# Row sums of an attention kernel: eight key tiles joined by five GpSimd additions and two adding DMAs

## The chip, the cores and the metric

The kernel runs on one core of a Trainium2 chip. A core has TensorE (PE, matrix products; its weight loads are listed as PEld), VectorE (DVE), ScalarE (ACT), GpSimd (POOL) and SyncE (SP), which work through their own instruction lists and meet at semaphores, and 16 DMA engines that all queues share. The metric is the device time of one execution in microseconds (us), the median of several runs.

## What is computed

A layer norm, an attention layer with 16 heads, a residual, then a dense layer with a two-expert LoRA, a layer norm and a residual, for 4 batches of 1024 rows of 512. The change concerns the softmax in the middle:

```python
scores = jnp.einsum('bhqd,bhkd->bhqk', q, k) * scale
probs = jax.nn.softmax(scores, axis=-1)
out = jnp.einsum('bhqk,bhkd->bhqd', probs, v)
```

The kernel computes exp(scores - maximum), multiplies it by v, and divides by the row sums only afterwards. So it needs, for each query and head, the sum of the exponentials over 1024 keys.

## The kernel before

Three stages follow one another: the projections of q, k and v (to about 320 us of the span), attention (to about 1190), and the output projection with the dense layer.

Attention goes through 16 units (`UNITS`), a unit being one batch and four heads (`HG`). A unit has 16 steps (`ESTEPS`): two halves of 512 queries, each with 8 key tiles (`KT`) of 128 keys. In a step s PE computes the four heads' scores of the next tile (L1020), two tiles of the running maxima of the next unit (L594), and the product of the step's exponentials with v (`weighted`, L1030). ScalarE takes the exponentials (L947) into one of six slots of `probs`; a tile's slot is used again six steps later, when `slot_free` has waited for all readers of the old tile. VectorE reduces the maxima (L609), which it must do before PE can write their two buffers again.

The sum over the key tiles of a half is made in three ways. GpSimd adds tiles 0 to 5 into `acc_p` by five additions (L918). A DMA that adds in flight (`end_acc`, L900, issued by GpSimd) adds tile 6 onto tile 7 in `probs`. PE multiplies ones with that tile (L1054) and with `acc_p` (L1058), four products each, one for each head, which adds up the 128 keys of a tile. This happens in step `SUM0` = 11 for the first half and in step `SUM1` = 3 of the next unit for the second. ScalarE copies the sums to `den` (L958).

SyncE (SP) issues the other DMAs from one queue in program order. In a unit u: the outputs of the half before (L828); then, once step 2 of the unit is done, six loads of q and k of unit u + 2 (`mx.load`, L575) and one of v (L824), 512 KB each; the sums of unit u - 1 (L833), which go to memory and come back spread over the partitions as `a_den_c` (L847); the outputs of the first half; the reciprocals that VectorE makes of `a_den_c` in step 10 (L988, stored by L852); and the rows of maxima of unit u + 1 (L580, L582), which PE needs in step 15. PE needs the loads of unit u + 2 in step 12.

In the last unit there are no maxima left. SP there starts the next stage (`start_ffn`, L854): weights, and x, o and reciprocals of the first four tiles. VectorE splits the weights into a high and a low part (L706, L708) and makes the first outputs. The sums of the last unit have their own rule (`BY_PE_LAST`), which the change leaves as it is.

## Time and profile before

| | us |
|---|---|
| median of 3 runs | 1458.35 (1458.24 to 1462.69) |
| the profiled execution, its own time | 1458.66 |
| its span | 1456.8 |
| PE busy | 1408.2 |
| GpSimd busy | 955.1 |
| VectorE busy | 972.2 |
| ScalarE busy | 795.1 |

The span is what the profiler saw between the first and the last instruction; 1.9 us lie around it. All times in the rows below count from the start of the span.

### The profile page before, as it was taken

The numbers are of one execution on the slowest core, as the hardware profiler recorded it, in microseconds if no ns is written. First come the engines' busy times: TensorE is split into PE (matmuls) and PEld (weight loads), VectorE is DVE, ScalarE is ACT, GpSimd is POOL, SyncE is SP. The second block draws the span as 40 slices with busy tenths as digits, with TensorE's granted clock in tenths as the row PEclk, the third lists the DMA queues.
The fourth block names the chain that finished last, engine by engine and source line by source line (L and its number), as shares of the span: only waits on it lengthen the run. The fifth ranks groups of instructions, "written<-read, shape, count | busy, mean of one in ns | idle before, by whom it ended". The sixth has DMA issues, their size and how long they took to land.

```text
span 1456.8 us, 24078 instructions
## 1 busy us (share of the span) xinstructions
PE 1408.2 (97%) x7360; PEld 876.5 (60%) x7360; DVE 972.2 (67%) x1588; ACT 795.1 (55%) x1444; POOL 955.1 (66%) x416
## 2 busy tenths in 40 slices
PE   6999999989999999999999999999999799999996
PEld 5887888864455545545454545545444258888885
DVE  5444434777777777776777777777774548788885
ACT  5323223115677676676776766767667554444442
POOL 0000000007898998989989889899898558888884
PEclk9999999989999999999999999999999899999999
DMA  7477454745347437536635644743712523444531
GB/s 274 157 196 262 174 184 147 202 137 119 82 96 175 101 84 168 122 80 149 139 86 127 149 96 106 170 97 84 175 39 75 146 74 109 123 133 127 127 110 45
DMA packets 120621, 191.05 MB, mean 131 GB/s; under 512 B 15716, under 2 KB 66532, under 8 KB 116708
## 3 DMA queue, kind: packets, MB, share of 16 engines
q1 hardware_dynamic: 116232, 158.79, 39.3%
q0 software_dynamic: 4320, 31.46, 10.9%
q8 instruction: 29, 0.48, 0.1%
q14 instruction: 40, 0.33, 0.1%
HBM read 98.92 MB, written 59.24 MB: 109 GB/s over the span
## 4 chain that ended last, share of the span: by engine, by line
PE 57%; POOL 11%; issue 5%; DVE 2%; DMA 2%; ACT 1%; POOLq 0%; SPq 0%; DVEq 0%
PE a_s L1020 18%; PE a_o L1030 17%; PE m_pm L594 15%; POOL f_on L1285 2%; POOL s_o_lo L1292 2%; POOL f_z L1302 2%; PE a_s L1058 2%; PE a_s L1054 2%; POOL f_x L1298 2%; POOL f_ln_a_rstd L1276 1%; DMA a_probs<-a_probs 1%; PE m_pm L1020 1%; DVE m_nmax L609 1%; PE a_s L77 1%; POOL f_ln_f_rstd L1276 0%
## 5 line engine op out<-in xcount | busy, mean ns | idle before, releaser
L609 DVE TENSOR_REDUCE m_nmax<-m_pm 128x1 f32<-128x1024 f32 x512 | 602.9, 1218 | 211.4 <-PE m_pm L594 209.2
L947 ACT ACTIVATE a_probs<-a_s 128x512 f32<-128x512 f32 x960 | 524.1, 598 | 195.0 <-PE a_s L1020 177.1
L918 POOL TENSOR_TENSOR a_acc_p<-a_acc_p,a_probs 128x2048 f32<-128x2048 f32 x124 | 570.9, 4604 | 19.7 <-ACT a_probs L947 8.4
L1020 PE MATMUL a_s<-m_q,m_k 98*128 98x512 f32 x960 | 368.2, 425 | 6.3 <-DVE a_ones L1006 4.3
L594 PE MATMUL m_pm<-m_k,m_q 96*128 96x512 f32 x1024 | 325.3, 400 | 3.0 <-DVE m_nmax L609 3.0
L1020 PEld LDWEIGHTS a_s<-m_q,m_k 98*128 98x128 f32 x960 | 181.1, 189 | 242.1 <-ACT a_probs L947 178.6
L1030 PE MATMUL a_o<-a_probs,a_vs 128*32 128x512 f32 x2048 | 273.6, 606 | 0.7 <-ACT a_probs L947 0.5
L918 POOL TENSOR_TENSOR a_acc_p<-a_probs 128x2048 f32<-128x2048 f32 x32 | 146.3, 4572 | 173.6 <-ACT a_probs L947 173.6
L594 PEld LDWEIGHTS m_pm<-m_k,m_q 96*128 96x128 f32 x1024 | 192.0, 190 | 44.2 <-DVE m_nmax L609 6.6
L241 POOL TENSOR_TENSOR q_rstd<-q_veps,q_mhalf 128x4 f32<-128x4 f32 x8 | 8.1, 1014 | 229.2 <-DVE q_veps L316 229.2
L77 PE MATMUL q_pp<-q_xT_hi,q_w_hi 128*128 128x512 f32 x256 | 104.2, 407 | 1.4 <-DVE q_xT_lo L324 1.4
L77 PE MATMUL q_pp<-q_xT_hi,q_w_lo 128*128 128x512 f32 x256 | 102.0, 398 | 0.0
L77 PE MATMUL q_pp<-q_xT_lo,q_w_hi 128*128 128x512 f32 x256 | 101.9, 398 | 0.0
L260 ACT ACTIVATE q_o_hi<-q_pp,q_bias 128x512 fp32r<-128x512 f32 x64 | 42.3, 683 | 107.3 <-PE q_pp L77 96.0
L330 DVE SCALAR_TENSOR_TENSOR q_o_lo<-q_pp,q_bias,q_o_hi 128x512 fp32r<-128x512 f32 x64 | 46.7, 749 | 79.3 <-ACT q_o_hi L260 78.9
L1030 PEld LDWEIGHTS a_o<-a_probs,a_vs 128*32 128x32 f32 x2048 | 40.3, 108 | 94.7 <-ACT a_probs L947 80.8
L1351 ACT CAST s_xT_hi<-m_pm 128x512 fp32r<-128x512 f32 x32 | 18.8, 588 | 82.3 <-PE m_pm L1547 82.2
L336 DVE TENSOR_TENSOR q_o_v<-q_pp,q_bv 128x512 f32<-128x512 f32 x32 | 22.1, 691 | 51.4 <-PE q_pp L77 51.4
L77 PEld LDWEIGHTS q_pp<-q_xT_hi,q_w_hi 128*128 128x128 f32 x256 | 48.7, 190 | 12.6 <-DVE q_xT_lo L324 1.8
L77 PEld LDWEIGHTS q_pp<-q_xT_hi,q_w_lo 128*128 128x128 f32 x256 | 48.6, 190 | 11.9
L77 PEld LDWEIGHTS q_pp<-q_xT_lo,q_w_hi 128*128 128x128 f32 x256 | 48.9, 191 | 10.8
L958 ACT COPY a_den<-a_s 128x512 f32<-128x512 f32 x32 | 18.8, 586 | 64.0 <-PE a_s L1058 64.0
(137 smaller groups left out, 1896.3 us busy)
## 6 DMA issues: line engine op xcount, KB each, us to landing
a_probs<-a_probs POOLq DMA_DIRECT2D x30, 1024.0 KB, 7.3
qk_hi<-q_o_hi SPq DMA_DIRECT2D x64, 256.0 KB, 2.4
qk_lo<-q_o_lo SPq DMA_DIRECT2D x64, 256.0 KB, 2.4
m_q<-qk_hi SPq DMA_DIRECT2D x32, 512.0 KB, 7.3
m_k<-qk_hi SPq DMA_DIRECT2D x32, 512.0 KB, 14.0
v_d<-q_o_v SPq DMA_DIRECT2D x32, 256.0 KB, 2.3
m_q<-qk_lo SPq DMA_DIRECT2D x16, 512.0 KB, 9.2
m_k<-qk_lo SPq DMA_DIRECT2D x16, 512.0 KB, 13.0
```

The costliest lines, as they stand in the source:

```text
L77: last = nc.tensor.matmul(out, w, x, start=start and k == 0 and j == 0, stop=stop and k == n - 1 and j == 2)
L260: nc.scalar.activation(o_hi[:, s], pp[:, s], ACT.Identity, bias=bias[:, m // G, m % G:m % G + 1], scale=1.0).then_inc(hi_done, 1)
L330: nc.vector.scalar_tensor_tensor(o_lo[:, s], pp[:, s], bias[:, m // G, m % G:m % G + 1], f32(o_hi[:, s]), ALU.add, ALU.subtract).then_inc( ...
L594: last = self.nc.tensor.matmul(self.pm[:, buf, keys], self.q[r][0:3 * DH, h, qt * P:(qt + 1) * P], self.k[r][0:3 * DH, h, keys], start=Tru ...
L609: self.nc.vector.tensor_reduce(self.nmax[:, r, m:m + 1], self.pm[:, m % 2], AX.X, ALU.max, negate=True).then_inc(self.taken[m % 2], 1)
L918: nc.gpsimd.tensor_tensor(acc_p[:, h], before, probs[:, (ESTEPS * r + s) % SLOTS], ALU.add).then_inc(padd_done, 1)
L947: nc.scalar.activation(probs[:, (ESTEPS * r + s) % SLOTS, h], score_bank(u, s, h), ACT.Exp, scale=SCALE).then_inc(s_taken, 1)
L1020: nc.tensor.matmul(score_bank(u, s, h), mx.k[r][0:STACK, h, kt * P:(kt + 1) * P], mx.q[r][0:STACK, h, half * QH:(half + 1) * QH], start=Tr ...
L1030: last = nc.tensor.matmul(po[rows_h, :], vs[:, r, kt, rows_h], probs[:, (ESTEPS * r + s) % SLOTS, h], start=kt == 0, stop=kt == KT - 1)
L1054: nc.tensor.matmul(pd[head * DH:(head + 1) * DH, :], ones[:, :], tile[:, head], start=n == 0, stop=False)
L1058: last = nc.tensor.matmul(pd[head * DH:(head + 1) * DH, :], ones[:, :], acc_p[:, h, head], start=False, stop=True)
L1285: nc.gpsimd.tensor_tensor(on[:, q], ot[:, q], rec[:, q], ALU.mult).then_inc(on_done, 1)
```

## The change

GpSimd still makes five additions in a half, in another order: tile 0 + tile 1 into `acc_p` (`first_pair`), tile 2 + tile 4 into a second accumulator `acc_b`, `acc_b` + tile 5, `acc_b` + tile 7, and, in the following half, `acc_p` + `acc_b` (`join`). Two adding DMAs put tiles 3 and 6 onto `acc_p`, the second one only after the first has landed. PE is left with one group of ones-products over `acc_p` a half, in steps 14 and 6. `acc_b` lies in the memory of `f_on`, which the last unit uses.

SP's loads of unit u + 2 are cut into three groups, each behind an adding DMA: four loads behind the last DMA of unit u - 1, two behind the first of unit u, v behind the second of unit u. v has a semaphore of its own. In unit 14, which loads no further unit, SP issues the weights, x, o and reciprocals for the next stage, and in unit 15 the smaller rest of them.

```diff
-BY_DMA, BY_PE_LAST = (6, 7), (3, 5, 6, 7)
+BY_PE_LAST, BY_POOL_LAST = (3, 5, 6, 7), (0, 1, 2, 4)
-SUM0, SUM0_LAST, SUM1 = 11, 10, 3
+SUM0, SUM0_LAST, SUM1 = 14, 10, 6
+RECIPROCALS = 10
...
+            def load_first_tiles(u):
+
+                sp.wait_ge(pv_done, ESTEPS * u + LOAD_AFTER)
                 ffn.load_weights(sp)
...
+            def load_gates(u):
+
+                sp.wait_ge(pv_done, ESTEPS * u)
+                sp.wait_ge(acc_ended, dma_added(u - 1, 1, 6))
+                ffn.load_gates(sp)
...
                 if exists(u - 1):
+                    store_outputs(u - 1, 1)
                     if is_last(u):
-                        start_ffn(u)
-                    store_outputs(u - 1, 1)
+                        load_gates(u)
+                    elif not exists(u + 2):
+                        load_first_tiles(u)
                     if exists(u + 2):
                         sp.wait_ge(pv_done, ESTEPS * u + LOAD_AFTER)
-                        mx.load(sp, u + 2, (r + 2) % RING, qk_hi, qk_lo)
-                        load_v(u + 2, (r + 2) % RING)
+                        sp.wait_ge(acc_ended, dma_added(u - 1, 1, 6))
+                        mx.load(sp, u + 2, (r + 2) % RING, qk_hi, qk_lo, (0, 1, 2, 3))
+                        sp.wait_ge(acc_ended, dma_added(u, 0, 3))
+                        mx.load(sp, u + 2, (r + 2) % RING, qk_hi, qk_lo, (4, 5))
                     store_sums(u - 1, 1)
                     spread_sums(u - 1)
                 store_outputs(u, 0)
                 if exists(u - 1):
                     store_reciprocals(u - 1)
+                    if exists(u + 2):
+                        sp.wait_ge(acc_ended, dma_added(u, 0, 6))
+                        load_v(u + 2, (r + 2) % RING)
...
+            def join(u, h):
+
+                wait(pool, padd_done, pool_done(u, h, "7"))
+                pool.wait_ge(acc_ended, dma_added(u, h, 6))
+                add(acc_p[:, h], acc_p[:, h], acc_b[:, :])
+
+            def add_tile_by_dma(u, r, h, kt):
+
+                exponentials(u, h, kt)
+                pool.wait_ge(padd_done, pool_done(u, h, "0+1"))
+                if kt == 6:
+                    pool.wait_ge(acc_ended, dma_added(u, h, 3))
                 pool.sem_inc(acc_ready, 1)
...
+                pool.dma_start(acc_p[:, h], slot(r, h, kt), accum_op=ALU.add).then_inc(acc_ended, DMA)
...
+            def half(u, r, h):
+
+                first_pair(u, r, h)
+                if h == 1:
+                    join(u, 0)
+                elif exists(u - 1):
+                    join(u - 1, 1)
+                add_tile_by_dma(u, r, h, 3)
+                second_pair(u, r, h)
+                add_to_second(u, r, h, 5, "2+4")
+                add_tile_by_dma(u, r, h, 6)
+                add_to_second(u, r, h, 7, "5")
...
-                    if s == SUM1 + 7 and exists(u - 1):
+                    if s == RECIPROCALS and exists(u - 1):
                         reciprocals(u - 1)
                     if is_last(u) and s == 1:
+                        dve.wait_ge(pv_done, ESTEPS * u)
                         ffn.split_weights(dve)
-                        dve.wait_ge(s_done, sum_use(u - 1, 1))
+                        dve.wait_ge(padd_done, joined(u - 1, 1))
...
-                alone = [] if is_last(u) else [probs[:, (ESTEPS * r + KT * h + BY_DMA[1]) % SLOTS]]
-                if not is_last(u):
-                    pe.wait_ge(acc_ended, DMA * (2 * u + h + 1))
-                for n, tile in enumerate(alone):
-                    for head in range(HG):
-                        nc.tensor.matmul(pd[head * DH:(head + 1) * DH, :], ones[:, :], tile[:, head],
-                                         start=n == 0, stop=False)
-                pe.wait_ge(padd_done, added(u, h, (BY_POOL_LAST if is_last(u) else BY_POOL)[-1]))
+                if is_last(u):
+                    pe.wait_ge(padd_done, pool_done_last(h, BY_POOL_LAST[-1]))
+                else:
+                    pe.wait_ge(padd_done, joined(u, h))
```

GpSimd's list, the second half of unit 14 and the start of unit 15, before (`a_s_taken` counts exponentials that are done, `a_padd_done` additions, `a_acc_ended` landed adding DMAs, `a_pv_done` steps of the product with v):

```order
L918 TENSOR_TENSOR a_acc_p<-a_probs 128x2048 [waits a_s_done,a_s_taken]
L918 TENSOR_TENSOR a_acc_p<-a_acc_p,a_probs 128x2048 [waits a_padd_done,a_s_taken] x4
L900 DMA a_probs<-a_probs 128x2048 [waits a_pv_done]
L918 TENSOR_TENSOR a_acc_p<-a_probs 128x2048 [waits a_s_done,a_s_taken]
L918 TENSOR_TENSOR a_acc_p<-a_acc_p,a_probs 128x2048 [waits a_padd_done,a_s_taken] x2
```

The same place after the change, with the second half of unit 14 and the first additions of unit 15:

```order
L939 TENSOR_TENSOR a_acc_p<-a_probs 128x2048 [waits a_s_done,a_s_taken]
L939 TENSOR_TENSOR a_acc_p<-a_acc_p,a_acc_b 128x2048 [waits a_acc_ended,a_padd_done]
L961 DMA a_acc_p<-a_probs 128x2048 [waits a_s_taken,a_padd_done]
L939 TENSOR_TENSOR a_acc_b<-a_probs 128x2048 [waits a_padd_done,a_s_taken]
L939 TENSOR_TENSOR a_acc_b<-a_acc_b,a_probs 128x2048 [waits a_padd_done,a_s_taken]
L961 DMA a_acc_p<-a_probs 128x2048 [waits a_acc_ended,a_s_taken,a_padd_done]
L939 TENSOR_TENSOR a_acc_b<-a_acc_b,a_probs 128x2048 [waits a_padd_done,a_s_taken]
L939 TENSOR_TENSOR a_acc_p<-a_probs 128x2048 [waits a_s_done,a_s_taken]
L939 TENSOR_TENSOR a_acc_p<-a_acc_p,a_acc_b 128x2048 [waits a_acc_ended,a_padd_done]
```

The one DMA at a half's end has become two between the additions, and an addition that waits for a landed DMA, the join of the half before, stands second.

SP's list in unit 13, the last that loads q, k and v, before:

```order
L575 DMA m_q<-qk_hi 32x4x1024 [waits a_pv_done]
L575 DMA m_q<-qk_hi 32x4x1024
L575 DMA m_q<-qk_lo 32x4x1024
L575 DMA m_k<-qk_hi 32x4x1024
L575 DMA m_k<-qk_lo 32x4x1024
L575 DMA m_k<-qk_hi 32x4x1024
L824 DMA a_vs<-v_d 128x1024
L833 DMA den_d<-a_den 4x512 [waits a_s_taken]
L847 DMA a_den_c<-den_d 128x32 [waits s_den_out1,s_den_out0]
L828 DMA o_d<-a_po_sb 128x512 [waits a_po_taken]
L852 DMA rec_d<-a_rec_c 128x32 [waits a_rec_done]
```

And after:

```order
L593 DMA m_q<-qk_hi 32x4x1024 [waits a_acc_ended,a_pv_done]
L593 DMA m_q<-qk_hi 32x4x1024
L593 DMA m_q<-qk_lo 32x4x1024
L593 DMA m_k<-qk_hi 32x4x1024
L593 DMA m_k<-qk_lo 32x4x1024 [waits a_acc_ended]
L593 DMA m_k<-qk_hi 32x4x1024
L856 DMA den_d<-a_den 4x512 [waits a_s_taken]
L870 DMA a_den_c<-den_d 128x32 [waits s_den_out1,s_den_out0]
L851 DMA o_d<-a_po_sb 128x512 [waits a_po_taken]
L875 DMA rec_d<-a_rec_c 128x32 [waits a_rec_done]
L847 DMA a_vs<-v_d 128x1024 [waits a_acc_ended]
```

The fifth load now waits for an adding DMA, the store of the sums stands behind it, and the load of v has moved behind the reciprocals.

## Rows read from the trace of the kernel before

**Rows 1.** The page, part 1: busy time and share of the span by engine

```profile
PE 1408.2 (97%) x7360; PEld 876.5 (60%) x7360; DVE 972.2 (67%) x1588; ACT 795.1 (55%) x1444; POOL 955.1 (66%) x416
```

**Rows 2.** Busy time by stretch, sum and mean of three units (549.20 to 707.27 us)

```profile
sum 158.10, PE 158.10 PEld 79.16 DVE 115.26 ACT 110.47 POOL 142.33; mean PE 52.70 PEld 26.39 DVE 38.42 ACT 36.82 POOL 47.44
```

**Rows 3.** Chain of work, 600 to 720 us: start, us, engine, tile, line, pieces

```profile
605.06 1.00 PE a_o L1030 x8
...
608.12 1.00 PE a_o L1030 x8
609.11 0.86 PE a_s L1054 x8
609.97 0.86 PE a_s L1058 x8
612.88 0.99 PE a_o L1030 x8
```

**Rows 4.** Line L1054: count, ns min/median/max, first and last start, shapes

```profile
L1054 PE MATMUL a_s<-a_probs,a_ones x240: 592/592/1064, 371.4 to 1143.4; 128*32 128x512 f32 x120
```

**Rows 5.** PE's waits, 380 to 1180 us: us in total, times, longest

```profile
PE a_s L1054 <- DMA a_probs<-a_probs: 10.8, 1, 10.8
```

**Rows 6.** Timeline of PE, last unit: start, us, instruction, count, [idle before, releaser]

```profile
1142.57 1.93 PE L1054 MATMUL a_s<-a_probs,a_ones 128*32 128x512 f32 x8 [10.82 <-DMA a_probs<-a_probs]
...
1145.90 0.73 PE L1020 MATMUL m_pm<-m_q,m_k 98*128 98x512 f32 x2
```

**Rows 7.** Busy time by stretch, last unit; the number before the last two is the clock

```profile
1142.00:1144.00 2.00, 1.43 (x8) 0.46 (x12) 1.90 (x4) 1.09 (x2) 0.00 (x0) 0.50 1.01 246
```

**Rows 8.** Timeline of GpSimd, 600 to 760 us

```profile
601.87 4.58 POOL L918 TENSOR_TENSOR a_acc_p<-a_probs 128x2048 f32<-128x2048 f32 x1 [2.50 <-ACT a_probs L947]
606.52 18.61 POOL L918 TENSOR_TENSOR a_acc_p<-a_acc_p,a_probs 128x2048 f32<-128x2048 f32 x4
625.07 0.88 POOL L900 DMA_DIRECT2D a_probs<-a_probs  x1
628.05 4.58 POOL L918 TENSOR_TENSOR a_acc_p<-a_probs 128x2048 f32<-128x2048 f32 x1 [2.10 <-ACT a_probs L947]
...
654.57 4.57 POOL L918 TENSOR_TENSOR a_acc_p<-a_probs 128x2048 f32<-128x2048 f32 x1 [2.47 <-ACT a_probs L947]
```

**Rows 9.** Tile a_probs: additions, DMA issues (ns min/median/max), landing of the adding DMAs

```profile
L918 POOL TENSOR_TENSOR a_acc_p<-a_acc_p,a_probs x124: 4569/4591/6368, 336.1 to 1171.9; 128x2048 f32<-128x2048 f32 x124
...
L900 POOL DMA_DIRECT2D a_probs<-a_probs x30: 851/870/1282, 356.7 to 1129.5; - x30
...
DMA to landing us min/median/max: 6.9/7.3/12.9
```

**Rows 10.** DMA, 600 to 655 us: GB/s in 40 slices of 1.375 us

```profile
GB/s 238 191 191 155 268 203 206 223 217 226 212 203 220 212 203 223 0 13 189 191 191 191 191 0 0 18 0 0 0 0 12 18 0 0 0 0 0 191 191 191
```

**Rows 11.** Timeline of SP, 600 to 660 us: start, us to issue, line, DMA

```profile
603.23 1.22 SPq L575 DMA_DIRECT2D m_q<-qk_hi  x2
...
611.64 0.62 SPq L833 DMA_DIRECT2D den_d<-a_den  x1
622.50 0.36 SPq L847 DMA_DIRECT2D a_den_c<-den_d  x1
```

**Rows 12.** SP's waits, whole span: us in total, times, longest

```profile
SPq L846 <- DMA den_d<-a_den: 130.7, 15, 10.0
```

**Rows 13.** DMA issues: count, KB each, median us to landing

```profile
a_den_c<-den_d SPq DMA_DIRECT2D x15, 16.0 KB, 1.7
```

**Rows 14.** Timeline of VectorE around step 10, 628 to 645 us

```profile
633.17 1.23 DVE L609 TENSOR_REDUCE m_nmax<-m_pm 128x1 f32<-128x1024 f32 x1 [0.70 <-PE m_pm L594]
634.31 0.34 DVE L988 RECIPROCAL a_rec_c<-a_den_c 128x32 f32<-128x32 f32 x1
```

**Rows 15.** Timeline of SP, last unit: first and last issues of `start_ffn`

```profile
1123.70 0.40 SPq L684 DMA_DIRECT2D s_w_raw<-wT  x1
...
1146.58 1.91 SPq L697 DMA_DIRECT2D s_rec<-rec_d  x4
```

## What the change was predicted to do

> **What bounds the kernel now.** I read the page first. TensorE (PE) is busy 97% of the span, while VectorE, ScalarE and GpSimd each stand at 55 to 67% [rows 1]. So in the attention stage work taken off PE shortens the time, and work put on another engine costs nothing until that engine's own loop is as long as PE's. The loop is one unit. GpSimd's first addition of a unit starts at 601.87 and that of the next at 654.57 [rows 8], so a unit repeats in 52.70 us; over three units the table by stretches has PE busy for all 52.70, GpSimd for 47.4, VectorE for 38.4 and ScalarE for 36.8 of them [rows 2]. A half unit is therefore 26.35 us. GpSimd is nearest to it, so the two questions are what PE loses and whether GpSimd, SyncE and the transfers still fit into the shorter loop.
>
> Second, the chain of work inside a unit shows what a sum costs PE: an ordinary step is 3.06 us from one weighted product to the next, the step with a sum 4.76 us, and the sum is two pieces of 0.86 us, the ones-product over tile 7 (L1054) and the one over the accumulator (L1058) [rows 3]. Third, PE's waits: through all of attention it waits almost only once, 10.8 us for an adding DMA [rows 5]. The timeline places the end of that wait at 1142.57 us, in the last unit, where the loads for the next stage run beside that DMA; after the wait the two ones-products take 3.33 us (1142.57 to 1145.90) instead of 1.72 [rows 6], at a granted clock of 0.50, the lower level of 1.2 GHz, after PE had stood idle [rows 7].
>
> **What the change removes.** L1054 goes: 30 groups (240 records at 8 a group [rows 4]) of 0.86 us on the chain [rows 3], 25.8 us. Every unit should then repeat in 52.70 - 1.72 = 50.98 us and a half in 25.49. Secondly, the last adding DMA of unit 14 is joined at step 6 of unit 15 rather than read at step 3, and most of the next stage's loads are issued a unit earlier. That aims at the 10.8 us wait and the 1.6 us at low clock behind it, 12.4 us.
>
> **What it adds on GpSimd.** Today a half takes five additions and one DMA issue: 4.58 us, then 18.61 us for four, then the issue, from 601.87 to 625.95 = 24.08 us, and after it 2.1 us idle until the next exponentials [rows 8]. The change keeps five additions (0+1, join, 2+4, +5, +7) and has two issues, so 24.08 + 0.87 = 24.95 us against 25.49. It fits with 0.54 us to spare if nothing in between waits. I laid the half out with zero at its first addition, the moment the exponentials of tile 1 are there; tile k's follow at 3.06(k-1), tile 7's 0.86 later for the sum. First pair 0 to 4.65; join to 9.3; first adding DMA issued at 9.2; 2+4 from 10.1 to 14.7 (tile 4 is there at 9.2); +5 to 19.35; second adding DMA at 19.3; +7 from 20.2 to 24.8 (tile 7 is there at 19.2). Then 0.7 us idle. The join of the other half ends at 25.5 + 9.3 = 34.8, and PE wants it in step 14 (or 6), after tile 6 of that half, at 25.5 + 15.3 = 40.8: 6 us of slack. ScalarE wants the slot of tile 2 back first, 5 us after 2+4 has ended. So lateness of GpSimd up to 5 us is hidden, but it is won back at only 0.54 us a half.
>
> **What it adds in transfers.** An adding DMA lands 6.9 us after its issue at best, 7.3 in the median and 12.9 at worst [rows 9], and alone it moves 191 GB/s (the slices of a steady 191), 5.5 us for its 1 MB [rows 10]. There will be 60 instead of 30. Loads of q, k and v move about 210 GB/s (the slices before) [rows 10], 2.5 us for 512 KB. The first group, four loads, is issued about 1.4 us after zero as now (603.23 against 601.87 [rows 8, 11]), perhaps 2 us as it also waits for the last DMA of the unit before (issued 6.2 before zero, landing 0.8 to 1.4 after it). It starts to move 2 us later and ends near 13.2. The first adding DMA of the unit, issued at 9.2, meets its last 2.5 us and lands near 18.4 to 19.1 rather than at 16.5. GpSimd asks for it at 19.3, so it does not wait. Then the second group (two loads, 5 us) and the second adding DMA (5.2 us) start to move together near 20.5; both are through by 30.4 to 31. PE needs the loaded tiles in step 12, near 34, so that is covered by 3 us; the join of the second half wants the adding DMA at 30.1, so at worst it waits 0.9 us.
>
> **Where a new wait can appear: the reciprocals.** The 8 KB store of the sums stands on the same queue as the loads and lands when what was queued ahead of it is through: today it is issued at 611.64 and the next step of its way, the load of a_den_c, at 622.50, and SyncE waits some 9 us there on the average of 15 units [rows 11, 12]. That load lands 1.7 us after issue [rows 13]. VectorE takes the reciprocal at 634.31, 10 us after that, with no wait before it [rows 14]. In the changed kernel the sums come three steps later, and the store is queued behind the second group. So it lands at 30.4 to 31.0 after zero, a_den_c is issued 0.2 later and is there at 32.3 to 32.9. The reciprocal keeps its step 10: 634.31 - 601.87 - 0.86 = 31.6. VectorE then waits 0.7 to 1.3 us with its next maxima queued behind it. VectorE is idle 0.70 us before each pair of maxima [rows 14] and the reciprocal takes 0.34 of that, so about 0.4 is free; the rest, 0.3 to 0.9 us, reaches PE, which waits for the buffers of the maxima and for the transposition in step 12. I take 0.5, in the lower half of this, since both ends count the two transfers as if they never overlapped; in 14 units that is 7 us, with bounds of 0 and (in the last rival below) 55.
>
> The Trainium skill, page "DMA: Bandwidth & Descriptors", section "Anatomy of one DMA — SWDGE (gpsimd) path", prices such a DMA at 2.0 us plus its bytes at 436 GB/s. For 1 MB that is an estimate of 4.4 us; the 30 of this trace took at least 6.9, so I do not use it; by it the store would land some 6 us earlier and the 7 us would fall away.
>
> **The last two units.** Weights, x and o for the first tiles (4 MB, 25 issues) now go out in unit 14 with no wait for the adding DMAs. Today the same stretch of issues lasts from 1123.70 to 1148.5 [rows 15], and the DMA beside it is the one that took 12.9. So the first adding DMA of unit 14 lands as late as 9.2 + 12.9 = 22.1, GpSimd is 2.8 us late, the second one lands late too, and the join comes some 5 us late, all but hidden by the slack above. The last unit's first additions run beside VectorE's splitting of weights, where one took 6.37 us [rows 9]. I leave 2.5 us for it; bounds 0 and the whole 12.4 that stood there.
>
> **The sum.** Against the profiled execution, 1458.66 us (span 1456.8; the median of the runs, 1458.35, is 0.3 lower): 1458.7 - 25.8 - 12.4 + 7 + 2.5 = 1430.
>
> **Rivals.**
> Free: both new terms are nothing and the time is 1458.7 - 38.2 = 1420.5. It needs the store of the sums to land by 30.1 instead of 30.4 or later, which is within what I can read; for it, too, speaks that packets of the two queues may overlap better than by the sum of both.
> GpSimd bound: if the two issues, or the longer list of semaphores before each instruction, cost 0.54 us more per half than I count, GpSimd sets the loop. At 1.4 us more a half is 26.35 again, the 25.8 us are gone and only the last unit's gain is left: 1458.7 - 12.4 = 1446. For it: one issue took 1.28 us where the median is 0.87 [rows 9] and the margin is 2%. Against it: additions follow one another within 0.07 us and hold 4.59 in the median [rows 8, 9], some of them with an adding DMA beside them.
> Slower: the adding DMAs of the half in which loads run land like the longest row. The first is then there at 22.1, the second group moves from 24, both end near 34, a_den_c is there at 36, VectorE waits 4.4 us and PE 3.9 of them. In 14 units 55 us: 1458.7 - 38.2 + 55 = 1476. It decides against the change from 38.2 / 14 = 2.7 us a unit, that is when the second group ends after 33. For it: the one DMA that ran beside a full queue of loads took 12.9. Against: those were loads in small rows, 25 of them, while the DMAs that met a single load or store stayed near 7.3. The Trainium skill, page "DMA: Bandwidth & Descriptors", section "Queues, rings and completion order", has each DMA engine take turns between its queues packet by packet. By that rule the adding DMA would not be held back until the loads are through; the row of 12.9 does not settle whether it was.
> That the change does not do what it says is excluded by the instructions' order: L1054 has no counterpart on PE.
>
> **Chances.** The forecast with a small wait (1423 to 1440) 0.55; free 0.18; GpSimd bound (1438 to 1450) 0.12; slower 0.10; between 1454 and 1463, which a measurement cannot tell from no change (0.3%), 0.05. Faster is thus 0.85, same 0.05, slower 0.10. The range for 8 in 10 goes from 1416, a little under the free case, to 1448.
>
> **What would show it.** Units repeating in 51.0 to 51.9 us instead of 52.70; one group of 0.86 us per sum on the chain; GpSimd idle under 1 us a half; VectorE's reciprocal with a wait of 0.7 to 1.3 us for a_den_c; the loads' second group landing near 31 after the unit's first addition; no wait of PE over 3 us in the last two units. I am wrong if GpSimd shows no idle time and PE waits for its additions, if an adding DMA beside loads lands after 10 us as a rule, or if the wait for the reciprocals is over 2.5 us.

## The result, and the profile after

The changed kernel takes 1449.39 us (median of 20 runs, 1444.58 to 1459.37) against 1459.59 us (1456.30 to 1462.69) for the kernel before, run beside it: a ratio of 0.9932, 95% interval 0.9919 to 0.9945. It is faster by 10 us, where 28.7 were forecast, and lies 1.4 us above the upper end of the range. The profiled execution took 1452.73 us (span 1450.9), 3.3 above its median; what is read from it is set against the profiled execution before (1458.66).

**What came as forecast.** The page of the changed kernel, its parts 1 and 3 (queue: packets, MB, share):

```profile
PE 1395.1 (96%) x7120; PEld 875.1 (60%) x7120; DVE 997.7 (69%) x1588; ACT 797.2 (55%) x1444; POOL 981.2 (68%) x446
...
q0 software_dynamic: 8640, 62.92, 21.3%
q8 instruction: 56, 0.92, 0.3%
```

Against [rows 1], PE has 240 matmuls less and GpSimd 30 DMA issues more; q0, the adding DMAs' queue, moves twice its bytes. The last line, q8, counts packets of instructions on their way to PE (e1_pad and e2_before_pad below lengthen PE's list alone, and of the two instruction queues only q8 changes by more than one packet). It is not among the rows before; the page of the kernel before has 29 packets there.

The chain of work in a unit, which answers to [rows 3] (start, us, engine, tile, line, pieces):

```profile
611.44 1.00 PE a_o L1120 x8
...
614.50 1.00 PE a_o L1120 x8
615.50 0.86 PE a_s L1144 x8
...
618.42 1.00 PE a_o L1120 x8
```

An ordinary step is 3.06 us as before, the step with a sum 3.92 instead of 4.76: one piece of 0.86 is gone. GpSimd's timeline, which answers to [rows 8]:

```profile
599.06 4.59 POOL L939 TENSOR_TENSOR a_acc_p<-a_probs 128x2048 f32<-128x2048 f32 x1 [1.07 <-ACT a_probs L1034]
603.59 4.62 POOL L939 TENSOR_TENSOR a_acc_p<-a_acc_p,a_acc_b 128x2048 f32<-128x2048 f32 x1
608.14 0.85 POOL L961 DMA_DIRECT2D a_acc_p<-a_probs  x1
608.75 4.87 POOL L939 TENSOR_TENSOR a_acc_b<-a_probs 128x2048 f32<-128x2048 f32 x1
...
624.41 4.59 POOL L939 TENSOR_TENSOR a_acc_p<-a_probs 128x2048 f32<-128x2048 f32 x1 [0.26 <-ACT a_probs L1034]
...
675.44 4.58 POOL L939 TENSOR_TENSOR a_acc_p<-a_probs 128x2048 f32<-128x2048 f32 x1 [0.64 <-ACT a_probs L1034]
```

From the second half of one unit to that of the next, 624.41 to 675.44, it is 51.03 us; 50.98 was forecast and 52.70 stood before.

**What did not.** PE's waits between 380 and 1180 us, the longest four, which answer to [rows 5]:

```profile
PE a_s L77 <- DVE s_o_lo L740: 11.5, 1, 11.5
PE a_o L1120 <- issue: 3.2, 2, 2.6
PE a_s L1108 <- ACT a_probs L1034: 2.9, 2, 2.7
PE a_s L1108 <- DMA m_q<-m_c_lo: 0.8, 3, 0.3
```

The wait of 10.8 us for an adding DMA is gone, and one of 11.5 us for VectorE has come. The second row is PE standing at the start of a pass of the loop over three units with nothing to wait for; the third is ScalarE late in unit 13. After the longer of the two stops of the second row, which ends at 543.39, PE runs at the lower clock, 0.50, for a while (busy time by stretch; the clock is the number before the last two):

```profile
544.00:546.00 2.00, 2.00 (x7) 0.96 (x4) 0.00 (x0) 0.31 (x1) 0.00 (x0) 0.50 0.02 7
```

The lengths of the units (from the first product with v of one to that of the next, PE's timeline; unit 15 to its last such product) say what each cost. Unit 0 is a unit of its own, the loop makes units 1 to 12 in four passes of three, and 13 to 15 follow it:

| kernel (runs below by label) | units 1 to 3 | 4 to 12 | 13 | 15 | packets on q8 | median, us |
|---|---|---|---|---|---|---|
| before | 158.2 | 474.6 | 54.0 | 58.0 | 29 | 1459.6 |
| changed | 154.4 | 469.2 | 55.5 | 59.2 | 56 | 1449.4 |
| e2_before_pad | 162.2 | 487.8 | 54.1 | 56.9 | 57 | 1481.3 |
| e1_pad | 155.3 | 459.5 | 57.9 | 57.4 | 29 | 1450.1 |
| e5_start | 156.4 | 459.5 | 57.9 | 59.0 | 29 | 1446.7 |
| e3_tiles | 156.4 | 464.8 | 52.1 | 47.9 | 57 | 1437.1 |
| e4_both | 154.9 | 459.5 | 57.8 | 47.9 | 29 | 1440.5 |
| e6_best | 156.6 | 459.5 | 59.1 | 47.9 | 29 | 1436.8 |
| e9_unit13 | 155.0 | 459.6 | 55.8 | 47.9 | 29 | 1433.1 |
| e10_dose | 155.4 | 460.7 | 52.7 | 48.0 | 29 | 1431.3 |
| e7_ungrouped | 157.1 | 478.4 | 53.3 | 58.4 | 56 | 1461.7 |
| e8b_extra | 153.9 | 465.4 | 52.3 | 59.3 | 56 | 1444.5 |

Two products of 0.86 us less in each of units 1 to 14 and one in unit 0 should have made units 0 to 14 shorter by 24.9 us; the two profiles show 799.4 and 789.6, 9.8 less. Of the missing 15.1 us, 8.2 lie in units 4, 7 and 10, the first of each pass after the first (56.3, 52.8 and 52.5 us, together 161.5, where three units of 52.82 less 1.72 would be 153.3), 3.3 in unit 13, and the rest mostly in small waits such as the last row above. In unit 4, which has the stop of 2.6 us, the stop is about half of the 5.2 us too many; the slower products behind it are the rest.

### The profile page after: what moved, and what is told of

Read it like the earlier page. It is cut to its first block, busy times and chain, and to the rows that moved or that the text cites. A ratio compares the mean times of both kernels' runs of the same rounds, so it can differ in the third digit from the quotient of the medians.

```text
span 1450.9 us, 23787 instructions
## 1 busy us (share of the span) xinstructions
PE 1395.1 (96%) x7120; PEld 875.1 (60%) x7120; DVE 997.7 (69%) x1588; ACT 797.2 (55%) x1444; POOL 981.2 (68%) x446
## 4 chain that ended last, share of the span: by engine, by line
PE 65%; DMA 5%; DVE 5%; issue 1%; POOL 0%; SPq 0%; ACT 0%; POOLq 0%; DVEq 0%; ACTq 0%
PE a_s L1108 17%; PE a_o L1120 15%; PE m_pm L612 14%; PE a_s L77 9%; PE a_o L77 4%; PE m_pm L77 3%; DMA m_q<-m_c_lo 2%; DMA a_acc_p<-a_probs 1%; PE a_s L1144 1%; DVE s_w_lo L728 1%; DMA den_d<-a_den 1%; DVE m_nmax L627 1%; PE m_pm L1633 1%; DMA a_den_c<-den_d 1%; DVE s_ag L728 0%
## 5 line engine op out<-in xcount | busy, mean ns | idle before, releaser
L939 POOL TENSOR_TENSOR a_acc_b<-a_acc_b,a_probs 128x2048 f32<-128x2048 f32 x60 | 283.0, 4717 | 4.4 <-ACT a_probs L1034 1.5
L1120 PE MATMUL a_o<-a_probs,a_vs 128*32 128x512 f32 x2048 | 277.1, 607 | 3.4 <-issue 3.2
L939 POOL TENSOR_TENSOR a_acc_b<-a_probs 128x2048 f32<-128x2048 f32 x30 | 146.3, 4878 | 3.6 <-ACT a_probs L1034 3.6
L939 POOL TENSOR_TENSOR a_acc_p<-a_acc_p,a_acc_b 128x2048 f32<-128x2048 f32 x30 | 138.6, 4621 | 10.6 <-DMA a_acc_p<-a_probs 10.6
L77 PE MATMUL a_s<-wo_hi,s_o_hi 128*128 128x512 f32 x128 | 52.1, 407 | 11.5 <-DVE s_o_lo L740 11.5
L961 POOL DMA_DIRECT2D a_acc_p<-a_probs x60 | 53.4, 890 | 7.7 <-ACT a_probs L1034 5.7
```

What stands on the lines that cost most here:

```text
L77: last = nc.tensor.matmul(out, w, x, start=start and k == 0 and j == 0, stop=stop and k == n - 1 and j == 2)
L939: nc.gpsimd.tensor_tensor(out_, a, b, ALU.add).then_inc(padd_done, 1)
L961: pool.dma_start(acc_p[:, h], slot(r, h, kt), accum_op=ALU.add).then_inc(acc_ended, DMA)
L1120: last = nc.tensor.matmul(po[rows_h, :], vs[:, r, kt, rows_h], probs[:, (ESTEPS * r + s) % SLOTS, h], start=kt == 0, stop=kt == KT - 1)
```

## The experiments

Theory A: PE's list of instructions has come to lie so that the loop's body is fetched anew in every pass, and PE stands at the start of a pass until the fetch is through. Theory B: in the last unit VectorE's splitting of weights stands still while GpSimd adds. C, D, E and F are told where they are tested. The ratio is to the kernel before, run on the same chip at the same time (medians 1457.6 for the first four runs, 1458.7 for e5 to e7, 1457.8 for the others).

**e1_pad.**

```diff
             pe.wait_ge(mx.stack_in[0], STACKED)
+            for _ in range(128):
+                pe.wait_ge(ones_set, 1)
             units(pe, unit)
```

> The changed kernel with 64 more instructions ahead of PE's loop over the units (128 waits for a semaphore that is already there); the work of a unit is the same. Theory A: in the changed kernel PE's list is shorter by the ones-products, and the body of the loop over three units now lies so that PE's instructions are fetched anew in every pass (the instruction queue moved 56 packets in the whole execution instead of 29, some nine in every pass, where the kernel before moved none between 513 and 1019 us); at the start of a pass PE stands for want of instructions, and units 4, 7 and 10 take 56.3, 52.8 and 52.5 us instead of about 51.2. Moved by 64 instructions the body fits again: the instruction queue goes back to 29 to 31 packets, units 4, 7 and 10 take 51.0 to 51.6 us, and the median is 6 to 8 us under the changed kernel's 1449.4, so 1441 to 1443.5. Rival: the start of a pass is late because of the adding DMAs' doubled traffic, or by the order of the work; then the place of the list in memory changes nothing: units 4, 7, 10 as in the changed kernel and the time within 2 us of 1449.4.

1450.11 us, ratio 0.9942 (0.9922 to 0.9962). The mechanism is as theory A has it: 29 packets, units 4 to 12 in 459.5 us, 51.0 to 51.2 each. The time missed its expectation by 7 us, since that left out the price of the 64 instructions (the pages count 23851 and 23787). PE's groups by line, from 300 to 335 us, show it (busy, mean ns, then idle before and its causes):

```profile
L1108 PE MATMUL a_s<-m_q,m_k 98*128 98x512 f32 x8 | 5.1, 708 | 10.5 <-issue 6.2 <-DVE a_ones L1094 4.3
```

They held up the start of attention by 6.2 us (0.10 us each). A part of the rest went into unit 13, which grew to 57.9 us.

**e2_before_pad.** The same lines in the kernel before.

> The kernel before with the same 64 instructions ahead of PE's loop over the units; nothing else. It puts the suspected cost into a kernel that does not have it. Theory A: the loop's body now spans one piece of fetched instructions more, so every pass fetches anew: 50 to 60 packets of the instruction queue instead of 29, the first unit of each pass after the first longer than 52.7 by 1 to 5 us, and a time 5 to 9 us above the kernel before, 1464 to 1468. Rival (the fetches of the changed kernel come of something else in it, or cost nothing): 29 packets or, if more, units of 52.7 to 52.9, and a time within 2 us of the kernel before.

1481.33 us, ratio 1.0158 (1.0144 to 1.0171): slower by 24 us, of which some 6 are the instructions themselves, and more than the 5 to 9 expected. The kernel before, with no other change to its work, now fetches in every pass, and PE stands at the turn of the loop. Its timeline at the end of unit 3:

```profile
549.10 0.40 PE L1020 MATMUL a_s<-m_q,m_k 98*128 98x512 f32 x1
552.31 0.79 PE L1020 MATMUL a_s<-m_q,m_k 98*128 98x512 f32 x1 [2.81 <-issue]
```

The last step of a pass takes 7.02 and the first of the next 4.98 us instead of 3.06 and 3.07, 5.6 to 5.9 us more at each of three turns, of which 2.81 is the wait shown; after it PE's granted clock is 0.50 from 552 to 556 us, and the products take longer. The rival, that fetches cost nothing, is out.

**e3_tiles.** The first part also moves the two tiles' ones-products to PE.

```diff
-BY_PE_LAST, BY_POOL_LAST = (3, 5, 6, 7), (0, 1, 2, 4)
+BY_PE_LAST, BY_POOL_LAST = (2, 3, 4, 5, 6, 7), (0, 1)
...
-                for before, kt in ((1, 2), (2, 4)):
+                for before, kt in ():
```

> The changed kernel with one thing changed in the last unit: tiles 2 and 4 of its halves are summed by PE's ones-products instead of by GpSimd additions, so GpSimd makes one addition a half there instead of three. Theory B: in the changed kernel VectorE's splitting of the weights and of the first outputs stands still while GpSimd's additions follow one another without a gap (one subtraction took 20.5 us beside them, against 6.8 before, and casts 4.8 instead of 0.4), which makes PE wait 11.5 us in step 12 of the last unit. With GpSimd idle from the join on, the splits take under 3 us each, the wait of 11.5 us is under 1, PE has four more groups of ones-products of 0.86 us (3.4 us), and no stretch at the lower clock follows: 8 to 12 us under the changed kernel, 1437.5 to 1441.5. Rival: VectorE is slowed there by the transfers of the next stage's loads or by waiting for them; then the splits stay at 4 to 20 us, PE waits about as long, and the time is 1449 to 1453, the four groups more.

1437.08 us, ratio 0.9877 (0.9846 to 0.9909): 12 us under the changed kernel. Unit 15 takes 47.9 instead of 59.2 us, and PE no longer waits for VectorE there. The loads of the next stage are the same in both kernels, so the rival, that they slow VectorE, is out. VectorE in the changed kernel, last unit:

```profile
1113.56 20.48 DVE L728 TENSOR_TENSOR s_w_lo<-s_w_raw,s_w_hi 128x2048 fp32r<-128x2048 f32 x1
1133.96 4.81 DVE L726 CAST s_ag<-s_ag_raw 128x544 fp32r<-128x544 f32 x1
1138.81 4.99 DVE L728 TENSOR_TENSOR s_ag<-s_ag_raw,s_ag 128x544 fp32r<-128x544 f32 x1
...
1157.34 2.29 DVE L740 TENSOR_TENSOR s_o_lo<-f_on,s_o_hi 128x2048 fp32r<-128x2048 f32 x1
```

And in e3_tiles:

```profile
1106.73 15.93 DVE L728 TENSOR_TENSOR s_w_lo<-s_w_raw,s_w_hi 128x2048 fp32r<-128x2048 f32 x1
1122.59 0.43 DVE L726 CAST s_ag<-s_ag_raw 128x544 fp32r<-128x544 f32 x1
1123.05 0.72 DVE L728 TENSOR_TENSOR s_ag<-s_ag_raw,s_ag 128x544 fp32r<-128x544 f32 x1
...
1128.76 2.29 DVE L740 TENSOR_TENSOR s_o_lo<-f_on,s_o_hi 128x2048 fp32r<-128x2048 f32 x1
```

GpSimd in e3_tiles, the end of its back-to-back additions and its next one:

```profile
1115.91 4.59 POOL L939 TENSOR_TENSOR a_acc_p<-a_acc_p,a_acc_b 128x2048 f32<-128x2048 f32 x1
1132.61 4.58 POOL L939 TENSOR_TENSOR a_acc_p<-a_probs 128x2048 f32<-128x2048 f32 x1 [12.11 <-PE m_pm L1108]
```

The large subtraction, 128 x 2048, takes 2.29 us where nothing is beside it (s_o_lo). s_w_lo ends at 1122.66, 2.2 us after GpSimd's addition at 1120.50, and after that the small operations take 0.43 and 0.72 us instead of 4.81 and 4.99, about one addition each. In the changed kernel s_w_lo ends at 1134.04, 2.2 us after the addition that ends at 1131.88; GpSimd pauses 0.14 us there before its next addition, which then takes 6.45 us. So s_w_lo stood through several additions that follow without a gap, and ended one free duration after the first one behind which GpSimd paused. That s_w_lo would itself be short in e3_tiles was wrong: in both kernels it meets the additions of the unit before.

**e10_dose.** One of the two tiles back on GpSimd, on top of e9_unit13 below.

```diff
-BY_PE_LAST, BY_POOL_LAST = (2, 3, 4, 5, 6, 7), (0, 1)
+BY_PE_LAST, BY_POOL_LAST = (3, 4, 5, 6, 7), (0, 1, 2)
...
-                for before, kt in ():
+                for before, kt in ((1, 2),):
```

> The kernel of the run before (1433.1 us) with tile 2 of the last unit's halves back on GpSimd, so that it makes two additions a half there, between the changed kernel's three and the one of the runs with both tiles on PE. A dose between the two for theory B: while GpSimd's additions follow one another, VectorE's subtraction of the weights' low part (s_w_lo) stands, and ends 2.3 us after the first gap. With one more addition of 4.6 us behind the join of half 0, that gap comes 4.6 us later: s_w_lo takes 20.5 instead of 15.9 us, the last split (s_o_lo) ends 4.6 us later, near 1137.5, still before PE asks for it at 1147; PE has two groups of 0.86 us less: 1.7 us less in all, 1431 to 1432, hardly to be told from 1433.1. Rival (the subtraction takes about 16 to 20 us by itself, whatever GpSimd does): s_w_lo stays at 15.9 us and s_o_lo ends where it did, 1133.

1431.27 us, ratio 0.9823 (0.9808 to 0.9837), within the expectation; by the intervals the time cannot be told from that of e9_unit13. VectorE, last unit, the first row from e9_unit13 for comparison:

```profile
1108.64 15.93 DVE L732 TENSOR_TENSOR s_w_lo<-s_w_raw,s_w_hi 128x2048 fp32r<-128x2048 f32 x1
...
1104.03 20.46 DVE L732 TENSOR_TENSOR s_w_lo<-s_w_raw,s_w_hi 128x2048 fp32r<-128x2048 f32 x1
...
1129.25 5.46 DVE L742 CAST s_o_hi<-f_on 128x2048 fp32r<-128x2048 f32 x1
1134.82 6.49 DVE L744 TENSOR_TENSOR s_o_lo<-f_on,s_o_hi 128x2048 fp32r<-128x2048 f32 x1
```

GpSimd in the same stretch:

```profile
1117.75 4.58 POOL L944 TENSOR_TENSOR a_acc_p<-a_acc_p,a_probs 128x2048 f32<-128x2048 f32 x1
1129.04 4.59 POOL L944 TENSOR_TENSOR a_acc_p<-a_probs 128x2048 f32<-128x2048 f32 x1 [6.71 <-PE m_pm L1113]
1133.78 5.39 POOL L944 TENSOR_TENSOR a_acc_p<-a_acc_p,a_probs 128x2048 f32<-128x2048 f32 x1
```

s_w_lo takes 20.46 instead of 15.93 us, as forecast, and ends 2.2 us after the last addition (1122.33). One thing was missed: the second half's additions come earlier than reckoned and catch s_o_hi and s_o_lo, each of which again ends one free duration after the addition beside it (1134.71 after 1133.63, 1141.31 after 1139.17). PE waits 1.7 us for s_o_lo. The rival, that the subtraction is slow by itself, is out.

**e4_both.** The edits of e1_pad and e3_tiles.

> The changed kernel with both edits: 64 instructions more ahead of PE's loop, and tiles 2 and 4 of the last unit summed by PE. If theories A and B hold and add up: 1449.4 - 7 - 10 = 1432, between 1428 and 1435, close to what was forecast for the change itself. If only one of them holds: 1437 to 1443. If neither: 1449 to 1453. Two gains that overlap (the lateness in the last unit hiding a late start of a pass) are not expected, since one lies in units 4, 7, 10 and the other in unit 15.

1440.50 us, ratio 0.9885 (0.9871 to 0.9900). The time lies where the expectation had put the case that only one theory holds. The table decides: both mechanisms are there side by side (459.5 us for units 4 to 12, 47.9 for unit 15), and the time is 8 us above the expectation for both; the two costs that e1_pad had shown, the 6.2 us of the instructions and the longer unit 13, account for about that much.

**e5_start.** The 64 instructions where PE is idle.

```diff
+            pe.sem_inc(pad, 1)
+            for _ in range(128):
+                pe.wait_ge(pad, 1)
             pe.wait_ge(ident_loaded, DMA)
```

> The changed kernel with the 64 more instructions at the very start of PE's list, where PE has nothing to do for 10.5 us, instead of ahead of its loop over the units, where they took 6.2 us. Theory A (the place of the loop's body decides whether it is fetched anew in every pass): the instruction queue moves about 29 packets, units 4 to 12 take 51.0 to 51.2 us, attention starts where it does in the changed kernel, and the time is about 5 us under the first run with 64 instructions (1450.1), less what the late exponentials of unit 13 give or take: 1443 to 1446. Rival (the gain in units 4 to 12 was one profile's luck, or what the instructions cost comes back elsewhere): 1448 to 1451.

1446.70 us, ratio 0.9906 (0.9881 to 0.9931), 0.7 above the expected band and 1.3 below the rival's. Units 4 to 12 are at 459.5 us, within half a microsecond of 474.6 less nine times 1.72. The DMA queues between 515 and 1005 us no longer have a row for q8; the changed kernel has 28 packets there, e2_before_pad 27, the kernel before none:

```profile
q0 software_dynamic: 5536, 40.37, 40.4%
q1 hardware_dynamic: 16240, 40.41, 34.1%
q14 instruction: 15, 0.12, 0.1%
```

So theory A holds for the passes, but less than half of what they gained reached the end: unit 13 took 2.4 us more and units 1 to 3 2.0 us more than in the changed kernel, and the intervals of the two kernels overlap.

**e6_best.** The edits of e5_start and e3_tiles.

> The changed kernel with the 64 instructions at the start of PE's list and with tiles 2 and 4 of the last unit summed by PE. It is meant to be the fastest. If both theories hold: 6 us under the run that had both with the instructions ahead of the loop (1440.5), 1433 to 1435.5. If the place of the list matters no more than the kernel with the last unit's edit alone showed in its fastest runs: as that one, 1436 to 1438.

1436.82 us, ratio 0.9828 (0.9808 to 0.9847): in the band of the second expectation, 1436 to 1438, and by its median no better than e3_tiles (the ratio is lower, the intervals just meet). In the time, then, the place of the list shows no gain here. The gain of the passes is given back in unit 13, 59.1 us. There ScalarE stands without a cause that the trace names, in e6_best:

```profile
1023.10 2.20 ACT L1038 ACTIVATE a_probs<-a_s 128x512 f32<-128x512 f32 x4
1031.19 0.59 ACT L1044 COPY a_po_sb<-a_o 128x512 f32<-128x512 f32 x1 [5.90 <-issue]
```

The DMA queues in the first 4 us of that stop, 1025.3 to 1029.3 us, and no third row:

```profile
q1 hardware_dynamic: 245, 0.90, 101.3%
q0 software_dynamic: 6, 0.05, 5.9%
```

q1 holds SyncE's loads, the second group, issued at 1023.47. It fills all 16 engines. A packet on the other instruction queue (q14) is seen only in the next stretch, from 1029.3 on.

**e9_unit13.** e6_best with one wait less.

```diff
-                        sp.wait_ge(acc_ended, dma_added(u, 0, 3))
+                        if not (isinstance(u, int) and u == UNITS - 3):
+                            sp.wait_ge(acc_ended, dma_added(u, 0, 3))
```

> The fastest kernel so far (64 instructions at the start of PE's list, tiles 2 and 4 of the last unit summed by PE; 1436.8 us) with one wait taken away: in unit 13 alone, the first after the loop over the units, the second group of loads goes out with the first instead of behind the unit's first adding DMA. Theory E: ScalarE stands 5.9 us in step 7 of unit 13 because a packet of its instructions, which it needs there for the first time, comes only after the 1 MB of that group; with the group through before, the packet comes at once: ScalarE's stop under 2.5 us, unit 13 in 53 to 55 us instead of 59.1, 3 to 5 us less in all, 1432 to 1434. Price expected against it: the adding DMA behind all six loads lands up to 4 us later, as in the run with all loads ungrouped, where units 6, 9 and 12 took 54 to 56 us. Rival F: what ScalarE waits for is the end of the loop itself, or the adding DMA; then its stop stays at 5 to 6 us and the time within 2 us of 1436.8.

1433.06 us (1432.32 to 1434.38), ratio 0.9832 (0.9819 to 0.9846). ScalarE at the same place:

```profile
1024.00 2.20 ACT L1039 ACTIVATE a_probs<-a_s 128x512 f32<-128x512 f32 x4
1028.79 0.59 ACT L1045 COPY a_po_sb<-a_o 128x512 f32<-128x512 f32 x1 [2.60 <-issue]
```

The stop is 2.6 us instead of 5.9 (under 2.5 was expected), and unit 13 takes 55.8 instead of 59.1 (53 to 55 expected): F falls. Theory E is borne out by the other traces too. In all of them ScalarE stops at this place and goes on 1.1 to 1.5 us after the end of a q14 packet. The packet begins 0.3 us into the stop in the kernel before, whose loads have landed by then (a stop of 1.9 us in all), and in e3_tiles, which issues the second group only at that moment (1.7 us). It begins 1.8 us into it in the changed kernel, whose second group is issued 1.2 us before the stop (3.7 us), and 3.8 to 4.2 us into it in the four kernels (e1_pad, e4_both, e5_start, e6_best) that issue it 1.6 to 1.9 us before (5.7 to 5.9 us). The loads thus lengthen a stop that is there without them. In the time it is not shown: the median is 3.8 us lower, but the two ratios cannot be told apart.

**e7_ungrouped.** The changed kernel without the two waits that cut the loads of q and k into groups.

```diff
-                        sp.wait_ge(acc_ended, dma_added(u - 1, 1, 6))
                         mx.load(sp, u + 2, (r + 2) % RING, qk_hi, qk_lo, (0, 1, 2, 3))
-                        sp.wait_ge(acc_ended, dma_added(u, 0, 3))
                         mx.load(sp, u + 2, (r + 2) % RING, qk_hi, qk_lo, (4, 5))
```

> The changed kernel with the six loads of q and k issued together once step 2 is done, as in the kernel before, instead of in groups behind landed adding DMAs (v stays where the change put it). It tests the part of the prediction on the transfers. Theory C (loads beside an adding DMA hold it back, up to the 12.9 us of the slowest one before): the first adding DMA of a unit lands 10 to 13 us after its issue instead of 8.6, GpSimd or the second adding DMA waits, units take 51.5 to 53 us, up to 20 us more in all. Rival D (an adding DMA and loads get through side by side and there is slack): units stay at 51.0 to 51.2, SyncE's wait for the stored sums gets shorter, the time stays within 2 us of 1449.4. A second point: in unit 13 ScalarE stood 3.7 to 5.8 us for nothing that the trace shows, while the second group of loads moved and a packet of its instructions came late; with all loads through by then, theory E expects under 2 us there, 2 to 3 us gained; if that stall has nothing to do with the loads, it stays.

1461.73 us, ratio 1.0029 (1.0014 to 1.0045): 12 us above the changed kernel, more than its gain. The landing of all adding DMAs together, and the waits from 320 to 1190 us:

```profile
DMA to landing us min/median/max: 6.9/7.8/13.7
```

```profile
POOL a_acc_p L959 <- DMA a_acc_p<-a_probs: 33.4, 10, 4.1
...
ACT a_probs L1032 <- DMA a_acc_p<-a_probs: 18.9, 9, 3.1
...
PE a_s L1106 <- ACT a_probs L1032: 9.5, 8, 1.9
```

The median over all adding DMAs, 7.8 us, hides the effect (it is 8.6 in the changed kernel). Sorted by their place in a unit, the first adding DMA lands 13.2 us after its issue in the median, 9.5 in the changed kernel; the second 7.4, and 11.0 in the changed kernel, where the second group of loads moves beside it. Theory C holds, by a way of its own: the first adding DMA of a unit lands late, and ScalarE waits for the slot of tile 3, which that DMA still reads; PE waits for ScalarE. Units 3, 6, 9 and 12 take 54 to 56 us; why these more than their neighbours is open. ScalarE's stop in unit 13 was to fall under 2 us; it is 2.9, against 3.7 in the changed kernel.

**e8b_extra.** Two small GpSimd additions in a half, on a scratch tile. (One addition of 128 x 512 was meant at first; its tile did not fit into SBUF, so there is no time for it.)

```diff
                 first_pair(u, r, h)
+                for n in (1, 2):
+                    nc.gpsimd.tensor_tensor(extra[:, n], extra[:, 0], extra[:, 0], ALU.add)
```

> The changed kernel with two small GpSimd additions more in every half but those of the last unit, 128 x 128 on a scratch tile, between the first pair and the join; by the last stage's additions (0.56 us for one element a partition, 1.28 us for 512) some 0.75 us each, 1.5 us a half. It measures how much room GpSimd has left. The prediction laid out 0.54 us of room a half: then a half is 1.0 us longer, units take 52.9 instead of 51.0 us, the time grows by some 26 us to 1475. The trace of the changed kernel shows some 1.4 us a half in which GpSimd waits: if all of that is room, units take 51.0 to 51.4 us and the time is 1449 to 1455.

1444.45 us, ratio 0.9920 (0.9902 to 0.9938), below both expectations; by the ratios it cannot be told from the changed kernel. GpSimd:

```profile
645.17 4.58 POOL L941 TENSOR_TENSOR a_acc_p<-a_probs 128x2048 f32<-128x2048 f32 x1 [0.23 <-ACT a_probs L1041]
649.71 0.76 POOL L987 TENSOR_TENSOR a_extra<-a_extra 128x128 f32<-128x128 f32 x2
650.42 4.60 POOL L941 TENSOR_TENSOR a_acc_p<-a_acc_p,a_acc_b 128x2048 f32<-128x2048 f32 x1
```

The two took some 0.8 us together, half of what was reckoned, and cost nothing: units away from the turns of the loop stay at 51.0. So there is more than 0.54 us of room, but how much more is not measured.

## Why the prediction missed

The forecast of 1430 lies 22.7 us under the profiled execution, 1452.73. By the two traces this is the sum of 15.1 us too much in units 0 to 14, 12.0 in unit 15 (10.8 less were forecast, 1.2 more came), 4.3 behind attention and, the other way, 7.0 for a wait that did not come and 1.6 by which attention starts earlier. The measured median, 1449.4, lies in the band of the rival "GpSimd bound" (1438 to 1450), but by chance: units repeat in 51.03 us where nothing else stands, and the GpSimd work that e8b_extra adds costs nothing, so GpSimd does not set the loop.

**The ones-products (25.8 us): right by the unit, not by the sum.** A unit repeats in 51.03 us where nothing else stands. The step that failed is "every unit should then repeat in 52.70 - 1.72 = 50.98 us". It took the passes for work alone. With 64 instructions ahead of them units 4 to 12 do it; without them PE's list, shorter by the products taken out, is fetched in each pass. e2_before_pad shows that a shift of the list is enough for that; that it was the shortening, and not another edit of PE's list, is argued from it. That the removal could lengthen the loop was no term and no rival.

**The last two units (12.4 us less 2.5): the old wait went, as forecast, and a new one took its place.** The step that failed is "the last unit's first additions run beside VectorE's splitting of weights", with 2.5 us left for it. It looked at what GpSimd loses, 6.37 us instead of 4.59 in [rows 9], and not at what VectorE loses. The loads issued a unit earlier let the splits begin at 1112 us, beside GpSimd's additions, and PE waited 11.5 us for the last of the splits. The sign "no wait of PE over 3 us in the last two units" failed with it. After the wait PE ran at the lower clock, as in [rows 7]; the busy time by stretch of the changed kernel (the clock is the number before the last two):

```profile
1160.00:1164.00 4.00, 4.00 (x10) 3.13 (x10) 0.00 (x0) 0.00 (x0) 0.00 (x0) 0.50 0.03 6
```

With the wait taken away by e3_tiles, unit 15 is 10.1 us shorter than before, though PE has 3.4 us more of ones-products there; the term with its 2.5 us was 9.9. The Trainium skill, page "SBUF — State Buffer", section "SBUF: two separate sides", has VectorE and GpSimd share one pair of ports, which a GpSimd operation, or a VectorE operation with two inputs there or in one of its fast modes, holds for its whole length while the other engine stands. The trace agrees: 20.5 and 15.9 us instead of 2.3, each ending 2.2 us after an addition behind which GpSimd paused.

**The reciprocals (+7 us): did not come, though two steps of the reckoning were wrong.** SyncE's timeline in the changed kernel, which answers to [rows 11]:

```profile
618.10 0.32 SPq L593 DMA_DIRECT2D m_k<-qk_lo  x1
...
619.18 0.62 SPq L856 DMA_DIRECT2D den_d<-a_den  x1
626.20 0.36 SPq L870 DMA_DIRECT2D a_den_c<-den_d  x1
```

And its DMA issues, which answer to [rows 13]:

```profile
a_den_c<-den_d SPq DMA_DIRECT2D x15, 16.0 KB, 4.5
```

The second group goes out 19.0 us after the unit's first addition (599.06), inside the 18.4 to 19.1 that were reckoned for the first adding DMA. But a_den_c is issued at 27.1, not at 30.6 to 31.2, as the next adding DMA did not share the engines with the loads: between 565.7 and 571 us, a unit earlier, with the DMA issued at 566.93, the loads' queue moved 265 packets and the adding DMA's one. In units 1 to 13 the first packet of this DMA comes 4.1 to 4.9 us after its issue; for those of the second halves, without loads, it is 1.4 to 1.8 us. The first step that failed is "both are through by 30.4 to 31": in the unit shown the loads have landed at 26.3 and the adding DMA at 30.5. The second is "That load lands 1.7 us after issue": beside the adding DMA it takes 4.5 us in the median, so a_den_c is there at 31.7 in this unit, and the reciprocal starts at 31.8. The two errors nearly cancel, and the term came to nothing with little to spare: VectorE waited for a_den_c 1.1 us in all from 500 to 1020 us. The 7 us put in for it made the miss smaller, by luck: without them the forecast would have been 1423. The Trainium skill, page "DMA: Bandwidth & Descriptors", section "Queues, rings and completion order", has each DMA engine take turns between its queues; here the loads went first, and the measurement decides. One of the prediction's signs of being wrong did come, "if an adding DMA beside loads lands after 10 us as a rule": the second of a unit lands after 11.0 us in the median (the first after 9.5). It cost little, as the layout had given it that time: in the unit shown GpSimd's join waits 0.6 us for it, where at worst 0.9 was reckoned.

**GpSimd: the order and the times were right, the room was not.** The layout's times hold to some 0.4 us up to the second adding DMA (issued 19.6 us after the first addition, 19.3 reckoned). The room was larger than 0.54 us, as an issue and the addition behind it overlap: 608.14 to 608.75 is 0.61 us, where 0.87 was counted. The rival "GpSimd bound" falls.

**The rival that ends slower** needed loads to hold back the adding DMAs. e7_ungrouped shows that they do, and it is 1.0029 of the kernel before; the grouping of the loads, which the prediction did not price by itself, is worth 12 us here. The rival's way, through the reciprocals, was not the one.

**Open.** The profile has 4.3 us more behind the last product with v than before (277.4 against 273.1). This number lies between 273 and 277.4 in all the profiles, with and without the wait for VectorE, so it is not put down to anything.

## What to carry to other kernels

Before a term of "so much less in each of n rounds" goes into a sum, look at the instruction queue's packets: the loop of the kernel before showed none from pass to pass, and after instructions were taken out it showed nine or ten in each, so count the packets of the changed program first. When a wait is removed by starting another engine's work earlier, ask what that work will now run beside: here VectorE's large subtraction stood until GpSimd's stream of additions paused, and each of the small operations for about one addition. And measure a gain where it arises and again at the next place that can give it back, as here in unit 13.

## What was not expected of the hardware

- A kernel's time depends on where a loop's body lies: 64 instructions that do nothing made the kernel before 24 us slower (6 us of it their own) and took 9.7 us out of units 4 to 12 of the changed one. The Trainium skill, page "Runtime: NRT & Kernel Launch", section "Instruction fetch mechanics", has an engine's instructions come in blocks by DMA, and a taken branch to a block that is not there stop the engine until it has come; with 27 packets between 515 and 1015 us in e2_before_pad, none before, and a stop of 2.81 us at the turn, the trace agrees.
- VectorE's casts with one input are held up by GpSimd too (4.81 us instead of 0.43), but its maxima, which read from PSUM, are not (1.22 us beside additions, as before).
- An engine's instruction packet can come late behind 1 MB of loads: ScalarE stood 5.9 us in e6_best at a place where it stands 1.9 us in the kernel before.
